# Next image's blocks in the last tile, two-operation centring on GpSimd and a cast moved from VectorE to ScalarE in a two-image attention block

## The diff under test

Four things change. GpSimd's centring (the halves of x_blk, and the high parts of x) becomes an add of the negated mean and a multiply by a column of ones in one instruction, where it was the add alone. Of the four groups of channels of x_hi GpSimd writes three and ScalarE one, where each wrote two. The cast of the first query projection's output (h_hi) goes from VectorE to ScalarE. At the change of images the loads of blocks 0 to 3 of the next image are issued as the last tile's scores are made, the weights and blocks 4 to 7 after the first chunk of its context, and statistics, coefficients, weight split, x_hi and x_lo of block 0 and its first query projection are done between the pieces of the last tile; block 1's x_hi and x_lo come ahead of the last output projections.

```diff
--- before.py
+++ after.py
@@ -84,6 +84,7 @@
         x_max = sb("x_max", [P, NC])
         rstd = sb("rstd", [P, NC])
         neg_mean = sb("neg_mean", [P, NC])
+        unit = sb("unit", [P, 1])
         e_bias = sb("e_bias", [P, NPAIR, NC])
         pair_max = sb("pair_max", [P, NPAIR, NC])
         pair_scale = sb("pair_scale", [P, NPAIR, NC])
@@ -123,7 +124,8 @@
             x_hi_odd = sb("x_hi_odd", [P, NC, BLK], F32R, region)
             x_lo_odd = sb("x_lo_odd", [P, NC, BLK], F32R, region)
 
-        WEIGHTS_END = (NW + 2 * NWQ) * TC // (2 * TC)
+        RAW_CHUNKS = -(-NW * TC // (2 * TC * KT))
+        SPLIT_CHUNKS = -(-(NW + 2 * NWQ) * TC // (2 * TC * KT))
         k_hi = sb("k_hi", [P, NO, HW], F32R)
         k_lo = sb("k_lo", [P, NO, HW], F32R)
         v_hl = sb("v_hl", [P, NT, 2 * TC], F32R)
@@ -294,18 +296,17 @@
                 pool.sem_inc(pool_ready, 1)
                 cols = slice(h * HALF, (h + 1) * HALF)
                 for c in range(NC):
-                    last = nc.gpsimd.tensor_scalar(x_blk[:, c, cols], x_blk[:, c, cols], neg_mean[:, c:c + 1], None,
-                                                   ALU.add)
+                    last = nc.gpsimd.tensor_scalar(x_blk[:, c, cols], x_blk[:, c, cols], neg_mean[:, c:c + 1],
+                                                   unit[:], ALU.add, ALU.mult)
                 last.then_inc(xkv_centred, 1)
 
             def x_high_rest(b, n, block, hi):
 
                 pool.wait_ge(q1_ready, START + results(b, n, 0) - NO)
                 pool.sem_inc(pool_ready, 1)
-                for c in range(NC // 2, NC):
-                    last = nc.gpsimd.tensor_scalar(hi[:, c], x_img[:, c, key_cols(block)], neg_mean[:, c:c + 1], None,
-                                                   ALU.add)
-                last.then_inc(xh_half, 1)
+                for c in range(1, NC):
+                    nc.gpsimd.tensor_scalar(hi[:, c], x_img[:, c, key_cols(block)], neg_mean[:, c:c + 1], unit[:],
+                                            ALU.add, ALU.mult).then_inc(xh_half, 1)
 
             def pt_low(t, chunks, first=False, last=False):
                 for c in chunks:
@@ -345,12 +346,12 @@
                     for c in range(NCH):
                         pool.wait_ge(pt_in[c], START + (b + 1) * (NT * 16 * NQ))
                     x_high_rest(b + 1, 0, 0, x_hi)
+                    pool.wait_ge(img_ready, b * NBLK + NBLK + 2)
+                    pool.wait_ge(pv_done, START + (b + 1) * (NT * NCH))
+                    x_high_rest(b + 1, 1, 1, x_hi_odd)
                     q_weights_low(b + 1)
                 for co in range(NC):
                     add_residual(b * NBLK + NBLK - 1, co, True)
-                    if more_images and co == 1:
-                        pool.wait_ge(img_ready, b * NBLK + NBLK + 2)
-                        x_high_rest(b + 1, 1, 1, x_hi_odd)
 
             def image(b, more_images):
 
@@ -402,16 +403,13 @@
 
             def load_q_weights(b):
 
-                sp.wait_ge(pv_done, START + b * (NT * NCH) - (NCH - -(-WEIGHTS_END // KT)))
+                sp.wait_ge(pv_done, START + b * (NT * NCH) - (NCH - RAW_CHUNKS))
                 load_weights(slice(0, NWQ), wq_in)
-                load_block(b, 2)
-                load_block(b, 3)
+                for n in range(NBLK // 2, NBLK):
+                    load_block(b, n)
 
             def load_rest(b):
-                sp.wait_ge(pv_done, START + b * (NT * NCH))
                 load_weights(slice(NWQ, NW), wkv_in)
-                for n in range(4, NBLK):
-                    load_block(b, n)
                 sp.dma_start(wg_raw[:], w_glob.rearrange("(r p) o -> p r o", p=P)).then_inc(wg_in, 16)
 
             def arrived(b, blocks):
@@ -493,15 +491,15 @@
                         sp.sem_inc(res_free, 1)
                     load_res(b, blk, 0)
                     load_res(b, blk, 1)
+                if last and more_images and i == TPB - 2:
+                    for n in range(NBLK // 2):
+                        sp.wait_ge(scores_ready, START + (b + 1) * (NT * NJ) - NJ + n + 1)
+                        load_block(b + 1, n)
                 if not last:
                     turn_tile(t0 + i + 1, lambda: load_q(b, blk * TPB + i + 3, (i + 1) % 2), lambda co: None,
                               edge=first)
                 elif i < TPB - 1:
                     turn_tile(t0 + i + 1, lambda: None, lambda co: None)
-                if last and more_images and i == TPB - 2:
-                    sp.wait_ge(scores_copied, START + (b + 1) * (NT * NJ))
-                    load_block(b + 1, 0)
-                    load_block(b + 1, 1)
 
             def step_project(b, blk):
 
@@ -513,14 +511,13 @@
                 for i in range(1, TPB):
                     step(b, blk, i, more_images, True)
                 if more_images:
+                    arrived(b + 1, range(0, 2))
                     load_q_weights(b + 1)
-                    arrived(b + 1, range(0, 2))
+                    arrived(b + 1, range(2, 4))
                 for co in range(NC):
                     store_out(b, blk, co, True)
                     if more_images and co == 1:
-                        arrived(b + 1, range(2, 4))
-                if more_images:
-                    load_rest(b + 1)
+                        load_rest(b + 1)
 
             def image(b, more_images):
 
@@ -571,6 +568,7 @@
         def _(act):
             def q2_weights_high(b):
                 act.wait_ge(wq_in, b * 16 + 16)
+                act.wait_ge(pv_done, START + b * (NT * NCH) - (NCH - SPLIT_CHUNKS))
                 nc.scalar.copy(wq_hi[:, WQ2:], w_raw[:, WQ2:NWQ]).then_inc(wq2_hi_done, 1)
 
             def q1_weights_high(b):
@@ -587,10 +585,14 @@
             def x_high_block(b, n, block, hi):
 
                 act.wait_ge(q1_ready, START + results(b, n, 0) - NO)
-                for c in range(NC // 2):
-                    last = nc.scalar.activation(hi[:, c], x_img[:, c, key_cols(block)], ACT.Identity,
-                                                bias=neg_mean[:, c:c + 1])
-                last.then_inc(xh_ready, 2)
+                nc.scalar.activation(hi[:, 0], x_img[:, 0, key_cols(block)], ACT.Identity, bias=neg_mean[:, 0:1])\
+                    .then_inc(xh_ready, 2)
+
+            def q1_high(b, n):
+                act.wait_ge(q2_ready, START + results(b, n, 0))
+                for oc in range(NO):
+                    act.wait_ge(q1_out, START + results(b, n, oc) + 1)
+                    nc.scalar.copy(h_hi[:, oc], lin[:, oc]).then_inc(h_hi_done, 1)
 
             def x_high_half(b, blk, h):
                 act.wait_ge(xkv_centred, b * (2 * (NBLK - 1)) + 2 * (blk - 1) + h + 1)
@@ -760,21 +762,22 @@
                 pt_high(t, 3, True)
                 ct_high(t - 1, g * NC, TPB - 2)
                 if more_images:
-                    deviation(b + 1)
+                    nc.scalar.activation(small[:, 5, 0:1], ident[:, 0:1], ACT.Sqrt)
                     act.wait_ge(img_ready, b * NBLK + NBLK + 1)
                     act.wait_ge(mean_known, b + 2)
                     act.wait_ge(pt_in[2], START + (b + 1) * (NT * 16 * NQ))
                     x_high_block(b + 1, 0, 0, x_hi)
+                    deviation(b + 1)
+                    q2_weights_high(b + 1)
+                    q1_weights_high(b + 1)
                 ctx_part_out(t, 1)
                 ct_high(t, g * NC, TPB - 1)
                 if more_images:
-                    q2_weights_high(b + 1)
-                    q1_weights_high(b + 1)
+                    act.wait_ge(img_ready, b * NBLK + NBLK + 2)
+                    act.wait_ge(pv_done, START + (b + 1) * (NT * NCH))
+                    x_high_block(b + 1, 1, 1, x_hi_odd)
                 for co in range(NC):
                     project_out(g, co, True)
-                    if more_images and co == 1:
-                        act.wait_ge(img_ready, b * NBLK + NBLK + 2)
-                        x_high_block(b + 1, 1, 1, x_hi_odd)
 
             def image(b, more_images):
 
@@ -783,6 +786,7 @@
                     finish_q1(b, n - 1)
                     act.wait_ge(img_ready, b * NBLK + (n + 1) % NBLK + 1)
                     x_high_block(b, n + 1, (n + 1) % NBLK, x_hi if n % 2 else x_hi_odd)
+                    q1_high(b, n - 1)
                     global_exp(b, pair, c)
                     if n >= 2:
                         finish_q2(b, n - 2)
@@ -792,6 +796,7 @@
                     if n == NBLK - 1:
                         keys_weights_high(b)
                 finish_q1(b, NBLK - 1)
+                q1_high(b, NBLK - 1)
                 global_exp(b, NPAIR - 1, 2)
                 finish_q2(b, NBLK - 2)
                 global_exp(b, NPAIR - 1, 3)
@@ -852,9 +857,9 @@
                               (w_hi[:, row + c, cols], lo[:, c])]
                 three(ps[:, bank], terms, done)
 
-            def q1(b, n, hi, lo):
+            def q1(b, n, hi, lo, parts=range(NO)):
```

(38 more changed lines are left out.)

## What the kernel has to compute

```python
# x: (2, 512, 64, 64) float32; TC = 256
def _proj(x, w, g, b):                      # 1x1 convolution, gain, bias, ReLU
    y = jnp.einsum('oc,bcn->bon', w, x)
    return jax.nn.relu(y * g[None, :, None] + b[None, :, None])

xn = _gn(x)                                 # group norm, 32 groups of 16 channels
xf = xn.reshape(b, c, n)                    # n = 4096
g_vec = jnp.mean(jax.nn.softmax(xf, axis=2) * xf, axis=2)
g_map = jnp.broadcast_to(g_vec[:, :, None], (b, c, n))
kv_in = jnp.concatenate([g_map, xf], axis=1)
q = _proj(_proj(xf, q_w1, q_g1, q_b1), q_w2, q_g2, q_b2)
k = _proj(_proj(kv_in, k_w1, k_g1, k_b1), k_w2, k_g2, k_b2)
v = _proj(kv_in, v_w, v_g, v_b)
sim = jnp.einsum('bcn,bcm->bnm', q, k) * tc ** (-0.5)
attn = jax.nn.softmax(sim, axis=-1)
ctx = jnp.einsum('bnm,bcm->bcn', attn, v)
out = _proj(ctx, o_w, o_g, o_b).reshape(b, -1, h, w)
return x + out
```

## Baseline

| | |
|---|---|
| median of 3 runs | 1998.15 us (1990.86 to 2001.99) |
| profiled execution, its own time | 1996.98 us |
| its span | 1995.2 us |
| busy PE, DVE, ACT, POOL | 1905.1, 1206.4, 891.2, 955.9 us |
| query stage of image 0, about 45 to 120 us | DVE busy 19.93, 19.93, 19.86 us in the three stretches of 20 us from 60 us on |
| attention stage, 300 to 900 us | PE busy 600.00 of 600.00 us |
| query stage of image 1, 1060 to 1100 us | PE busy 37.90, DVE 36.94, ACT 29.70 of 40.00 us |
| key and value stage of image 1, 1120 to 1200 us | PE busy 72.16, POOL 60.09 of 80.00 us |

### One profiled run, no edit

The page is one execution under the profiler, slowest core; times in us unless marked ns, Lnnn a source line. Parts: engine busy times, 40 slices in busy tenths (PEclk is TensorE's granted clock), DMA queues, the critical chain, the costliest instruction groups (busy, mean ns, idle before and its releaser), DMA issues.

```text
span 1995.2 us, 30987 instructions
## 1 busy us (share of the span) xinstructions
PE 1905.1 (95%) x9656; PEld 1613.9 (81%) x9656; DVE 1206.4 (60%) x2300; ACT 891.2 (45%) x1319; POOL 955.9 (48%) x510
## 2 busy tenths in 40 slices
PE   2889999999999999999989989999999999999998
PEld 1678778888888888888867878888888888888886
DVE  7976766565656565555679566655454555555552
ACT  2653344434443444444457433444444344444443
POOL 2447534434444444444464673444445453444344
PEclk9999999999999999999989999999999999999999
DMA  6122144554554545555582221454545444444543
GB/s 240 43 85 63 58 101 118 134 130 131 128 135 107 142 101 142 120 141 128 130 271 104 64 72 47 106 119 120 127 113 129 110 121 100 121 109 120 120 119 101
DMA packets 223148, 232.76 MB, mean 117 GB/s; under 512 B 21504, under 2 KB 189696, under 8 KB 223104
## 3 DMA queue, kind: packets, MB, share of 16 engines
q1 hardware_dynamic: 223104, 232.23, 43.9%
HBM read 72.76 MB, written 25.17 MB: 49 GB/s over the span
## 4 chain that ended last, share of the span: by engine, by line
PE 81%; DVE 7%; DMA 3%; POOL 3%; issue 3%; SPq 2%; ACT 1%; POOLq 0%; DVEq 0%; ACTq 0%
PE ps L844 46%; PE ps L913 22%; PE ps L917 12%; POOL x_blk L297 2%; DMA x_img<-in_x_dram 1%; DVE e_img L1153 1%; DVE x_lo L1063 1%; DMA x_blk<-in_x_dram 1%; POOL h_lo L275 1%; DVE x_lo_odd L1063 1%; SPq L395 1%; SPq L456 1%; PE ps L927 1%; DVE x_lo L1071 1%; DVE max_part L1322 1%
## 5 line engine op out<-in xcount | busy, mean ns | idle before, releaser
L314 POOL TENSOR_TENSOR pt_lo<-pt_raw,pt_hi 128x1024 fp32r<-128x1024 f32 x256 | 619.8, 2437 | 781.6 <-ACT pt_hi L688 780.1
L1188 DVE TENSOR_SCALAR_CACHE_REDUCE probs<-ps 128x512 f32<-128x512 f32 x512 | 351.0, 690 | 511.3 <-PE ps L844 502.2
L913 PE MATMUL ps<-v_hl,pt_hi 128*128 128x512 f32 x2048 | 520.2, 396 | 1.0 <-ACT pt_hi L688 1.0
L913 PEld LDWEIGHTS ps<-v_hl,pt_hi 128*128 128x128 f32 x2048 | 369.7, 189 | 68.9 <-ACT pt_hi L688 1.6
L688 ACT CAST pt_hi<-pt_raw 128x1024 fp32r<-128x1024 f32 x256 | 267.4, 1045 | 324.9 <-DMA pt_raw<-probs 308.0
L844 PE MATMUL ps<-k_hi,q_hi 128*128 128x512 f32 x1024 | 399.3, 390 | 0.4 <-DVE probs L1188 0.4
L844 PE MATMUL ps<-k_lo,q_hi 128*128 128x512 f32 x1024 | 399.0, 390 | 0.0
L844 PE MATMUL ps<-k_hi,q_lo 128*128 128x512 f32 x1024 | 398.7, 389 | 0.0
L1201 DVE STREAM_TRANSPOSE probs<-probs 128x1024 f32<-128x1024 f32 x248 | 309.0, 1246 | 112.3 <-ACT probs L680 99.3
L680 ACT ACTIVATE probs<-probs,neg_max 128x1024 f32<-128x1024 f32 x256 | 292.3, 1144 | 40.6 <-DVE neg_max L1213 40.6
L917 PEld LDWEIGHTS ps<-v_hl,pt_lo 128*128 128x128 f32 x2048 | 279.8, 191 | 23.2 <-POOL pt_lo L314 3.0
(11 more groups left out here) (143 smaller groups left out, 2210.2 us busy)
## 6 DMA issues: line engine op xcount, KB each, us to landing
pt_raw<-probs SPq DMA_DIRECT2D x1000, 128.0 KB, 2.7
x_res<-in_x_dram SPq DMA_DIRECT2D x96, 256.0 KB, 3.3
x_img<-in_x_dram SPq DMA_DIRECT2D x16, 1024.0 KB, 12.2
out_dram<-y_out SPq DMA_DIRECT2D x60, 256.0 KB, 2.6
x_blk<-in_x_dram SPq DMA_DIRECT2D x28, 512.0 KB, 3.8
q_scratch<-lin SPq DMA_DIRECT2D x32, 256.0 KB, 2.1
q_raw<-q_scratch SPq DMA_DIRECT2D x64, 128.0 KB, 2.4
pt_raw<-turned_first SPq DMA_DIRECT2D x24, 128.0 KB, 2.7
```

Source lines behind the costliest of these rows:

```text
L314: nc.gpsimd.tensor_tensor(pt_lo[:, at].rearrange("p m (a j) -> p m a j", a=NQ), pt_raw[:, c].rearrange("p a m j -> p m a j"), pt_hi[:, at] ...
L913: nc.tensor.matmul(bank, pt_hi[:, at, k], v_hl[:, m], start=(m == 0), stop=False)
L1188: nc.vector.tensor_scalar(score_cols(j), ps[:, S_BANK + j % RING_S], SCALE, None, ALU.mult, ALU.max, accum_out=blk_max[:, j:j + 1]).then_i ...
```

## Measured

New time over old: 0.9847, so faster.

The change makes the kernel faster: 1966.49 us median (1963.93 to 1970.80, 4 runs) against 1996.82 us (1990.86 to 2001.99, 4 runs) in the same comparison, a ratio of 0.9847 with a 95% interval of 0.9831 to 0.9863. That is 1.5%, clear of the noise. The profiled execution's span falls from 1995.2 to 1968.9 us, 26.3 us; it is the slowest of the four of the kernel after (1970.80 us).

A forecast was written before the change was run, and what follows sets the result against it. It took TensorE to bound attention, untouched, and VectorE to pace the query stage; 8 + 5 + 12 + 6 less 2 made 29 us, cut to 26: 1972 us, between 1956 and 1988, with 0.87 for faster.

The forecast's parts named there:

- poor path: GpSimd's centring, key and value stage: 4.1 ns a column against 2.9 for a two-input subtraction, so the add alone seems slow.
- The centring: Key and value stages: the two-operation form gives back 3.5 us a block, 6 us an image, 12 us in all.
- The 600 ns assumed: GpSimd's centring of 256 columns in the two-operation form, supposed to take some 600 ns instead of 1040 ns.
- the cap: Key and value stage: the gain is limited by TensorE's 5.6 us idle from 180 to 260 us, 6 us an image.
- The casts: Query stage: taking casts off VectorE saves 1.1 us in each of 8 blocks, 8 us first image, 5 us second.
- ScalarE and GpSimd have room: Query stage: ScalarE, 15.64 us busy of 20, can take the casts, and GpSimd a third group.
- The change of images: Between the images: earlier loads, coefficients and the first projection fill most of TensorE's idle time, 6 us, less 2.
- the 1 to 2 us feared on the queue: Change of images: four blocks of x ahead of the last tile's transposes on the DMA queue may take 1 or 2 us back.
- The way to a slower kernel: Key and value stage: centring at 1500 ns loses 52 us against 17 gained, 2033 us; slower had chance 0.06.

## Afterwards

### Why the total was right and most of its terms were not

**The main cause: one instruction form on GpSimd.** The prediction held that GpSimd's centring runs on a poor path, because one input of 256 columns took 1040 ns where a subtraction of two inputs of 512 columns took 1481 ns, and that add and multiply in one would be quicker. That is shown: the median fell from 924 to 556 ns. With this edit alone the kernel took 1969.72 us against 1998.54, a ratio of 0.9859 (0.9839 to 0.9879), and with everything but this edit 1992.91 us, 0.9971 (0.9957 to 0.9986). The whole change measures 0.9847. In the key and value stage of the kernel before every block waits in turn for its load, for GpSimd's centring, for the high and low parts, and for GpSimd's subtraction that comes after the next block's centring. Shortening the centring took GpSimd off that path and left TensorE busy 110.83 of 111.80 us. It is the second operation that counts: where half of the centrings had the number 1.0 in place of the column of ones, they took 639 ns by median, and the kernel 1967.42 us.

On this the Trainium skill's "GPSIMD Engine Reference", "3.1 Elementwise — side-by-side cycle accounting", says that a two-input tensor_tensor costs about 2.6 cycles per element; at the 1.2 GHz that the section reckons with, that is an estimate of 2.2 ns. The trace roughly agrees: 2436 ns on average for 1024 columns in the kernel after, 2.4 ns a column. The add alone, with one input, took 924 / 256 = 3.6 ns, and with the multiplication 556 / 256 = 2.2 ns.

**The step that failed first: the size of that term.** The centring was put at 12 us, 6 an image; the two stages gave 11.0 and 11.5. The 600 ns assumed was near the 556 measured. Wrong was the cap: the idle time of TensorE was read from 80 us of the stage (5.6 us) and taken for the whole. The stage is 122.8 us long and had 8.9 us of idle time. Nor is idle time all that can be won: it fell by 7.9 us, and the busy time fell too, from 113.94 to 110.83 us. Of these 3.1 us some 1.5 (an estimate) lie behind one wait of 2.31 us for GpSimd's subtraction at 155 us, where seven matmuls took 0.63 us instead of 0.39 and began 0.43 us apart instead of 0.23; the granted clock from 145 to 165 us was 0.91. Without the waits it is 1.00 throughout.

**The casts, forecast at 8 + 5 us.** The forecast let VectorE save 1.1 us in each block of the first image: 0.68 us of casts, and 0.42 us that were said to pass before the subtraction that needs them. That second part was misread. The chain of waits has 0.42 us of "issue" and then one subtraction; the timeline of VectorE has both subtractions from 69.91 us on, so that the 0.42 us are part of the first of them. The chain, and then VectorE's instructions, in the kernel before:

```profile
69.32 0.68 DVE h_hi L1086 x2
70.09 0.42 issue
70.51 0.69 DVE h_lo L1091
```

```profile
69.24 0.76 DVE L1086 CAST h_hi<-lin 128x512 fp32r<-128x512 f32 x2
69.91 1.29 DVE L1091 TENSOR_TENSOR h_lo<-lin,h_hi 128x512 fp32r<-128x512 f32 x2
```

In the kernel after the two subtractions still take 1.29 us (from 70.86 us on). So a block can save 0.67 us at most, and it saved 0.6: with the cast put back on VectorE the blocks of the first image came 10.16 us apart on average (h_lo from 48.87 to 120.02 us), and with the cast on ScalarE 9.55 us (50.49 to 117.32).

Of the gain little arrived. The two query stages are 1.1 us shorter each than in the kernel before, and in the first image the quick centring alone gave the same 1.1 us. With the old order of loads the cast's move and GpSimd's third group together were worth 0.5 us (1969.23 against 1969.72 us), which the intervals don't resolve. What took it back:
- In the first image VectorE's first block came later, since its subtraction now waits for ScalarE, which makes a group of x_hi before the cast: h_lo starts at 50.49 us instead of 48.06 (48.87 with the cast put back). Seven blocks on, it is 3.3 us ahead (117.32 instead of 120.65).
- Then TensorE, after an idle time of 3.28 us as before, ran some matmuls at the lower clock, so that of 2.7 us gained at the first key projection (116.9 instead of 119.6) 1.1 reached the next stage. With the quick centring alone that projection came at 118.5 us and nothing was lost behind it, so the stage ended at 126.8 us in both:

```profile
116.94 0.50 PE L849 MATMUL ps<-x_hi,w_hi 128*128 128x512 f32 x1 [3.28 <-DVE w_lo L1171]
...
118.14 0.63 PE L849 MATMUL ps<-x_hi,w_lo 128*128 128x512 f32 x1
...
121.39 0.39 PE L849 MATMUL ps<-x_hi,w_hi 128*128 128x512 f32 x1
```

- In the second image TensorE leaves less to win: from 1040 to 1060 us it is busy 20.00 us, from 1060 to 1080 us 17.82 us with VectorE at 19.90. The last five blocks come 8.2 us apart (h_lo from 1037.56 to 1078.50 us) where they came 8.6 us apart (1048.44 to 1091.21).
- With the third group on GpSimd, VectorE's subtractions of the second image are longer: 5.1 of the 7.4 us of casts return that way, and they were as long with the cast put back (37.2 us against 32.7) and with the old order of loads. In the first image they were not (32.3 against 32.0 us). That ScalarE and GpSimd have room was read from busy shares, and for GpSimd that room is not always free.

The move of the cast is worth more where the third group is in place. With the cast put back on VectorE and three groups on GpSimd the kernel took 1976.05 us, some 8 us more than the kernel after and 6.3 us more than with the quick centring alone. Of the 5.6 us between the profiled executions of these last two, 4.4 lie in matmuls at the lower clock at the start of the key projections, whose cause stays open.

**The change of images, forecast at 6 less 2 us.** Earlier loads, coefficients and a first projection were to fill TensorE's idle time there, 6 us, and the four blocks of x, ahead of the last tile's transposes on the DMA queue, were to take 1 or 2 us back. With the new order the ratio is 0.9847 and with the old 0.9851; the intervals, 3 to 4 us to either side, show no gain. Profiled executions take 52.1 to 57.1 us there with the new order and 55.1 to 57.1 with the old. Together with the query stage behind it the new order took 127.5, 125.3 and 124.3 us in three kernels (the kernel after, the one with the number 1.0, and one with x_lo made ahead of the weights), and the old order 126.5 and 126.4 us beside the quick centring: at most a gain of 1 or 2 us. The loads did come early and filled the DMA queues (share 0.97 from 960 to 980 us) while ScalarE's wait for the last tile's first transposed chunk grew only from 2.51 to 2.88 us, so the 1 to 2 us feared on the queue did not come. In the traces the end is set by a row of small dependent steps (means, variances, the inverse deviation, weight split, x_lo) beside GpSimd's work on the last tile; no run shows what a shorter row would give.

**The way to a slower kernel**, that the second operation would cost GpSimd time (1500 ns a centring) and the kernel take 2033 us, is refuted by the 556 ns.

So the total, 1972 us forecast and 1966.5 measured, was near by luck: its errors cancelled. 17 us were expected of the other parts (8 + 5 + 6 less 2), and they give 2 us beside the quick centring (0.9847 against 0.9859, not resolved) and 5.6 us without it. 12 us were expected of the centring, which gives 29 by itself. Of those 29, some 23 are the two key and value stages; the other 5 in its profile are spread over the remaining stretches, 1.1 in the first query stage, 2 at the change of images and 1.7 in the second image's attention stage, and were not traced further.

### What to carry to other kernels

Compare an engine's time per column between its instruction forms before moving work off it: one input dearer than two inputs can be a sign of a slow form, and here a multiplication by one, added to the same instruction, was worth 1.4% of the kernel. Measure the idle time of the pacing engine over the whole stage, not in a window that happens to lie in it, before capping a gain with it, and look at the clock behind its waits. Before counting an "issue" time in a chain of waits as idle, look in the timeline whether the engine was working in it. And when work is taken off VectorE, count what the same edit adds on GpSimd, since VectorE can pay it back in longer instructions.

### What the runs showed of the hardware

A GpSimd add with one operation took 924 ns (median) for 256 columns of float32, and the same add with a multiplication behind it 556 ns, 0.60 of the time, with the second operand as a column; where half of them had the number 1.0 instead, those took 639 ns and the others 547. For 512 columns (x_hi) the shortest took 1556 ns with one operation and 762 ns with two.

VectorE can be held up for nearly a whole GpSimd instruction. In the kernel after, a VectorE product of four elements, 0.16 us in the kernel before, took 2.33 us and ended at 987.73 us, when GpSimd's run of three subtractions ended. In two further kernels with the same code there the same product took 2.25 us (start us, length us):

```profile
985.40 2.33 DVE L1310 TENSOR_TENSOR small<-small 128x4 f32<-128x4 f32 x1
```

```profile
980.53 7.18 POOL L315 TENSOR_TENSOR pt_lo<-pt_raw,pt_hi 128x1024 fp32r<-128x1024 f32 x3 [3.80 <-ACT pt_hi L690]
```

The Trainium skill's "SBUF — State Buffer", "Who interferes with whom", says that a VectorE instruction with two inputs in SBUF contends with a GpSimd instruction that reads SBUF, and that the ports the two share are an exclusive lock. The trace agrees: VectorE's 2.33 us end with the GpSimd subtraction beside it, which takes 2436 ns on average.

TensorE's matmul of 512 columns is shown with 0.63 us instead of 0.39 where the granted clock is at the lower of its levels, 1.2 GHz instead of 2.4. At the first key projection of the first image TensorE had been idle 3.3 us in all eight profiled executions. In five the clock then fell and 7 to 13 matmuls took 0.62 us or more, and the stretch from there to the first matmul on g_vec took 9.9 us, once 11.1. In three it stayed, and the stretch took 8.3 us: the kernel before, the one with the quick centring alone, and the one with the single add in the kernel after. The five all have both the quick centring and three groups on GpSimd, so the drop seems to go with the kernel rather than with chance; what decides it stays open.
